# Mixing sums of blocks 4 to 9 and 12, 13 by accumulating DMA, and a rebuilt front of the last tile

## The chip, the cores and the metric

The kernel runs on one core of one Trainium2 chip. The metric is device time in microseconds. An execution of one program on one core is timed several times; the median is compared.

## The reference

The input is x (2048 tokens of 512 features, in two sequences). Two blocks follow, each as `x = x + layernorm(block(layernorm(x)))`.

```python
# block 1
res = hidden_states
h = res + mamba2(rmsnorm(res, ln1_w), ...)          # state space layer, chunks of 128
mlp = silu(rmsnorm(h, ln2_w) @ gate_w.T) * (h2 @ up_w.T) @ down_w.T     # 1792 wide
return h + mlp
# block 2: x (.., 512) is four streams of 128
x_norm = x * rsqrt(mean(x * x) + 1.19e-7)
H_res = sinkhorn_log(x_norm @ W_res.T + H_res_base)    # 4 x 4 a token, 50 iterations, tau 0.1
H_pre = softmax(x_norm @ W_pre.T + H_pre_base); H_post = softmax(x_norm @ W_post.T + ...)
H_res = (1 - g) * I + g * H_res
y = einsum(x_streams, H_pre) @ W_branch
return einsum(H_res, x_streams) + einsum(y, H_post)
```

## The kernel before

All work is in tiles of 256 tokens (NA = 8 tiles), each of CA = 2 blocks of 128 tokens, 16 blocks in all. Every engine has its own hand-written stream of instructions, tied by semaphores.

The first part (to about 330 us) does the state space layer of every tile. The second part takes 8 tiles x NJ = 14 slices of the MLP: for every slice w of NI = 112 TensorE makes gate, up and down products with weights split in a high and a low part; ScalarE makes the silu (`gate_silu`) and rounds g to its high part (`glu_high`); VectorE multiplies (`gate_up`) and makes the low part (`glu_low`). A slice is a "beat", planned at BEAT = 4.4 us.

In the gaps of the beats, and after the last beat (LAST), lies the rest of each tile. `mlp_out` sums the MLP's output with h and takes its statistics; POOL makes its scale (`out_scale`); `x1_sum` makes x1, the residual; POOL makes its scales (`x1_scales`); `streams` normalizes; TensorE transposes (L2263), ScalarE copies, TensorE multiplies by the logit weights (L2273); `logits` and `mixer_inputs` read them, ScalarE takes the exponentials (`exps`), `sinkhorn` runs 50 iterations of six small dependent operations (L1695 to L1711) and ends at L1715. Each tile is one unit (unit u is tile u). `x_pre` weights the streams for the branch product (branch transpose L2280, product L2284).

Mixing a block: ScalarE writes the branch's share (`branch_share`, L2148) into one of MX = 2 slots `mix`, then four products of streams with mixers (`product`, L2158) into one of two slots `prod`; each is added to `mix` by VectorE (`add_products`, L1847), or, for the blocks in MOVED = range(10, 13), by a DMA that POOL issues with an addition at its destination (`move_products`, `add_product`, L2063). A product waits until the addition two before it is done, an add on POOL for the one before it. Block 14 is mixed in 16 steps on VectorE itself (`mixing`, L1784). Then come statistics (`mix_stats`, L1760), POOL's scale (`mix_scale`), ScalarE's normalization (L2173), `final` (L1872) and the store. Blocks 14 and 15 (LATE) lie in place of the up weights, and end with ScalarE's `x1_again` (L2168) and two VectorE operations (L1860, L1865).

The order on each engine comes from a planner that is run when the kernel is built. It keeps a clock `now`, walks through the beats, and in the time left takes pieces from three lists: `chains` (Sinkhorn steps; a chain may step again 0.235 us after its last step, a step costs 0.112), `front` and `wide` (in that order; the last tile's front goes ahead of the chains). Each piece sets due times in `due` for TensorE, ScalarE, POOL and SyncE, which take their steps in the order of these times. Before LAST `tensor_slot` places TensorE's steps at thirds of a beat and `scalar_slot` places ScalarE's at two points of it. ADD = 4.2 us is the planned time of an add by DMA.

## Time and profile before

| | us |
|---|---|
| median of 3 runs | 958.41 (956.3 to 959.62) |
| the profiled execution | 955.84 |
| its span, first to last instruction | 954.1 |
| TensorE matmul busy | 790.3 (83%) |
| VectorE busy | 797.1 (84%) |
| ScalarE busy | 432.1 (45%) |
| POOL busy | 141.2 (15%) |
| TensorE's granted clock, mean | 0.934 |

The windows give the busy time of each engine in a stretch of the span; the waits say whom an engine stood idle for; the timeline has single instructions with their start and duration in us; the chain is the work that ended last, followed back. A line number is a line of the kernel.

### The profile page before, as it was taken

How to read it: one execution, taken by the hardware profiler on the slowest of the kernel's cores; microseconds unless marked ns; L12 is line 12 of the kernel's file. 1: busy time of each engine (PE TensorE's matmuls, PEld its weight loads, DVE VectorE, ACT ScalarE, POOL GpSimd, SP SyncE). 2: the span in 40 equal slices, each digit the busy share in tenths (PEclk: the TensorE clock that was granted, in tenths of full speed). 3: DMA queues.
4: the chain of work that ended last, by engine and by line, in shares of the span. 5: the costliest groups of instructions: out<-in, count | busy, mean ns of one | idle time of the engine just before them, and what ended most of it. 6: DMA issues, size and time to landing. Idle time of an engine off the chain costs nothing.

```text
span 954.1 us, 18048 instructions
## 1 busy us (share of the span) xinstructions
PE 790.3 (83%) x5408; PEld 706.3 (74%) x5408; DVE 797.1 (84%) x3837; ACT 432.1 (45%) x1120; POOL 141.2 (15%) x291
## 2 busy tenths in 40 slices
PE   4799999999997898999999999999999999921000
PEld 4688788788775876999998899898899899820000
DVE  6988888898786466479899799798898998999987
ACT  6446556555566444231324622732822643712453
POOL 2123223213121000100102101001011020020221
PEclk9899999999999999999999999999999999955555
DMA  9001011011024254621323222133232232101421
GB/s 338 39 24 67 1 67 66 18 48 44 22 80 186 95 153 137 204 59 57 100 68 100 87 70 101 56 103 98 56 115 93 61 103 76 45 23 23 78 55 45
DMA packets 35877, 77.71 MB, mean 81 GB/s; under 512 B 4304, under 2 KB 6992, under 8 KB 35280
## 3 DMA queue, kind: packets, MB, share of 16 engines
q1 hardware_dynamic: 34064, 73.58, 23.3%
q0 software_dynamic: 1728, 3.15, 1.9%
q8 instruction: 36, 0.59, 0.2%
q14 instruction: 49, 0.40, 0.1%
HBM read 57.31 MB, written 16.25 MB: 77 GB/s over the span
## 4 chain that ended last, share of the span: by engine, by line
PE 33%; DVE 20%; ACT 5%; DMA 3%; issue 3%; POOL 1%; SPq 0%; POOLq 0%; DVEq 0%; ACTq 0%
PE bank L170 20%; PE bank L2251 10%; DVE colv L1708 2%; DVE colv L1705 2%; DVE pm L1711 2%; DVE rowv L1698 2%; DVE pm L1701 2%; DMA down_lo_scr<-dn_lo 2%; DVE rowv L1695 2%; ACT prod L2158 2%; PE bank L2273 2%; DMA dn_raw<-in_down_w 1%; PE bank L2263 1%; DVE th L1495 1%; DVE g_lo L1503 1%
## 5 line engine op out<-in xcount | busy, mean ns | idle before, releaser
L170 PE MATMUL bank<-h_hi,up_hi 128*128 128x256 f32 x448 | 128.5, 287 | 3.8 <-DVE up_lo L1463 3.8
L170 PE MATMUL bank<-h_hi,gate_hi 128*128 128x256 f32 x448 | 127.4, 284 | 0.7 <-PEq L308 0.7
L170 PE MATMUL bank<-h_lo,up_hi 128*128 128x256 f32 x448 | 126.6, 283 | 0.0
L170 PE MATMUL bank<-h_hi,up_lo 128*128 128x256 f32 x448 | 126.6, 283 | 0.0
L170 PE MATMUL bank<-h_hi,gate_lo 128*128 128x256 f32 x448 | 125.4, 280 | 0.0
L170 PE MATMUL bank<-h_lo,gate_hi 128*128 128x256 f32 x448 | 124.9, 279 | 0.0
L2107 ACT CAST g_hi<-th 128x256 fp32r<-128x256 f32 x100 | 40.5, 405 | 136.7 <-DVE th L1495 136.7
L1079 PE MATMUL bank<-u_hi,win_hi 128*128 128x256 f32 x320 | 98.7, 308 | 3.1 <-DVE u_lo L758 1.4
L2100 ACT ACTIVATE th<-bank 128x256 f32<-128x256 f32 x100 | 38.3, 383 | 138.7 <-PE bank L170 138.5
L2251 PE MATMUL bank<-dn_hi,g_hi 128*128 128x512 f32 x224 | 90.6, 404 | 2.7 <-DVE g_lo L1503 2.7
L1079 PE MATMUL bank<-u_hi,win_lo 128*128 128x256 f32 x320 | 91.2, 285 | 0.0
L1079 PE MATMUL bank<-u_lo,win_hi 128*128 128x256 f32 x320 | 91.2, 285 | 0.0
L170 PEld LDWEIGHTS bank<-h_hi,up_hi 128*128 128x128 f32 x448 | 85.3, 190 | 7.3 <-DVE up_lo L1463 7.1
L170 PEld LDWEIGHTS bank<-h_hi,gate_hi 128*128 128x128 f32 x448 | 84.2, 188 | 5.7 <-ACT th_early L610 0.9
L2251 PE MATMUL bank<-dn_lo,g_hi 128*128 128x512 f32 x224 | 88.4, 394 | 0.0
L2251 PE MATMUL bank<-dn_hi,g_lo 128*128 128x512 f32 x224 | 87.9, 392 | 0.0
L170 PEld LDWEIGHTS bank<-h_hi,gate_lo 128*128 128x128 f32 x448 | 84.2, 188 | 4.3 <-issue 0.5
L170 PEld LDWEIGHTS bank<-h_lo,up_hi 128*128 128x128 f32 x448 | 85.7, 191 | 0.0
L170 PEld LDWEIGHTS bank<-h_hi,up_lo 128*128 128x128 f32 x448 | 85.4, 191 | 0.1
L170 PEld LDWEIGHTS bank<-h_lo,gate_hi 128*128 128x128 f32 x448 | 84.3, 188 | 0.0
L2158 ACT ACTIVATE prod<-xs,pm 128x128 f32<-128x128 f32 x232 | 73.6, 391 | 19.3 <-DMA mix<-prod 16.5
L1705 DVE TENSOR_REDUCE colv<-pm 128x8 f32<-128x32 f32 x400 | 77.0, 200 | 1.6
(232 smaller groups left out, 2125.0 us busy)
## 6 DMA issues: line engine op xcount, KB each, us to landing
dn_lo<-down_lo_scr SPq DMA_DIRECT2D x98, 256.0 KB, 2.7
x_t<-in_x SPq DMA_DIRECT2D x8, 512.0 KB, 4.5
h_scr<-h SPq DMA_DIRECT2D x8, 512.0 KB, 2.6
h2t_scr<-h2t SPq DMA_DIRECT2D x8, 512.0 KB, 2.9
h_first<-h2t_scr SPq DMA_DIRECT2D x8, 512.0 KB, 3.8
hm<-h_scr SPq DMA_DIRECT2D x8, 512.0 KB, 4.4
xs<-in_x SPq DMA_DIRECT2D x8, 512.0 KB, 4.6
gate_raw<-in_gate_w SPq DMA_DIRECT2D x1, 3584.0 KB, 17.4
```

Of the source, the lines that this page charges most:

```text
L170: ins = t_.matmul(out, wv[:, j, k * P:k * P + P], hv[:, m % 2, k, :], start=(n == 0), stop=(n == 3 * KD - 1))
L1079: ins = t_.matmul(bank[:, c * TA:c * TA + TA], wv[:, k, col:col + P], uv[:, k, :], start=(n == 0), stop=(n == 3 * KD - 1))
L1695: s.done(v.tensor_reduce(row, by_row(p4), AX.X, ALU.add))
L1698: s.done(v.reciprocal(row, row))
L1701: s.done(v.scalar_tensor_tensor(by_row(p4), row_b(u), SCALE_UP, by_row(p4), ALU.mult, ALU.mult))
L1705: s.done(v.tensor_reduce(col_v(u), by_col(p4), AX.X, ALU.add))
L1708: s.done(v.reciprocal(col, col))
L1711: s.done(v.scalar_tensor_tensor(flat_i(p4), col_b(u), 1.0 if k == SINK - 1 else SCALE_UP, flat_i(p4), ALU.mult, ALU.mult))
L2100: a.activation(th_of(i), b_gate[i % 2][:, 0:TA], ACT.Silu).then_inc(th_ready, 1)
L2107: a.copy(g_hi[:, q, :], th_of(i)).then_inc(gh_ready, 1)
L2158: ins = a.activation(prod_of(b, n)[:, ii * P:ii * P + P], xs[:, b % XS, n * P:n * P + P], ACT.Copy, scale=block_mixer(b, ii, n))
L2251: ins = t_.matmul(b_down[t][:, :], gv[:, q, t * P:t * P + P], wv, start=(j == 0 and n == 0), stop=(j == NJ - 1 and n == 2))
```

## The change

- The additions of blocks 4 to 11 go by DMA (MOVED was 10 to 12). Blocks 12 and 13 (PAIR) are made together: their products have places of their own (in the space of the up weights, one in `hm`), and the two blocks' adds by DMA alternate, each waiting only for its own block's last one.
- The last tile has a front of its own, `last_front`: the first block's sum starts after half of the last down product, POOL makes the first scale block by block (`last_out_scale`), x1 itself is transposed, since the logit weights have had their column means subtracted (`logit_weight_means` on TensorE in slice 8, `centre_logit_weights` on VectorE in slice 10), and one power instead of two stands ahead of the logits (`last_x1_scales`). The normalization of x1 comes behind. The first block's logits and the second's have a bank each.
- In all units the factor 10 and the shift go into ScalarE's exponentials, so VectorE has one operation less there, and the softmax is a chain of its own (`softmax`) beside `sinkhorn`.
- Blocks 14 and 15: block 15's products are placed as soon as the mixers are there; `final` subtracts the mean at once and does scale and addition in one operation.
- Margins: transposes of the streams are due 1.3 in place of 0.5 us after the streams, the logits 1.2 in place of 0.65 after the copy, the branch transpose 1.2 in place of 0.4, the branch product 1.1 in place of 0.4.
- In the first part one of two `rms_out(1, 1)` is gone, and the low part of w_out (`wout_low`) is made after the first decayed scores.

```diff
-                    rms_out(1, 1)
...
                         decay_scores(m, q, 0)
+                        if isinstance(m, int) and m == 0:
+                            wout_low()
...
-                return up_raw[:, n, :] if b in LATE and n >= 2 else prod[:, (shared.index(b) * 4 + n) % 2, :]
+                if b in PAIR:
+                    i = 2 * n + b - PAIR[0]
+                    return up_raw[:, 7 + i, :] if i < 7 else hm[:, 0, :]
+                return up_raw[:, n, :] if b in LATE and n >= 2 else prod[:, n % 2, :]
 
             def mix_of(b):
+                if b in PAIR:
+                    return up_raw[:, 5 + b - PAIR[0], :]
                 return up_raw[:, b - LATE[0], :] if b in LATE else mix[:, turn[b] % MX, :]
-            MOVED = range(10, 13)
+            MOVED = range(4, 12)
+            PAIR = (NBLK - 4, NBLK - 3)
...
+                    def centre_logit_weights():
+                        dve.wait_ge(wm_done, 1)
+                        means = b_lg[:, 0:NLOG].rearrange("p (o k) -> p o k", o=1).broadcast_to([P, KD, NLOG])
+                        v.tensor_tensor(wlog[:, :, :], wlog[:, :, :], means, ALU.add).then_inc(wl_ready, 1)
...
+                        out_sum(0)
+                        yield 0.65
+                        out_stats(0)
+                        yield 0.6
+                        out_sum(1)
+                        yield 0.6
+                        out_moments(0)
+                        yield 0.15
+                        out_stats(1)
+                        yield 0.65
+                        out_moments(1)
+                        yield 0.15
+                        for t in range(CA):
+                            while now[0] < due["last out scale", t] + 1.0:
+                                yield None
+                            x1(t)
+                            made[t] = now[0] + 0.75
+                            yield 0.66
+                        for t in range(CA):
+                            x1_stats(t)
+                            yield 0.62
+                        dve.wait_ge(x_stats, NBLK)
+                        v.memset(idles[:, 1:2], 0.0)
+                        for t in range(CA):
+                            v.bn_aggr(xm[:, first + t, :], x6[:, t, :]).then_inc(mom_x, 1)
+                        yield 0.2
+                        dve.wait_ge(mom_x, NBLK)
+                        v.tensor_scalar(xq[:, first:first + CA], xm[:, first:first + CA, 1], 1.0 + EPS_MHC, EPS_MHC * EPS,
+                                        ALU.mult, ALU.add).then_inc(mom_x, 1)
+                        due["last x1 scales", m] = now[0] + 0.1
+                        for t in range(CA):
+                            b = first + t
+                            if t == 0:
+                                bank_session(made[t] + 0.1, "transpose", b)
+                            else:
+                                copies["transpose", b] = bank[1]
+                                bank[1] += 1
+                                due["transpose", b] = max(made[t], due["transpose", b - 1]) + 0.1
+                            due["transpose copy", b] = max(due["transpose", b] + 1.1, due.get(("transpose copy", b - 1), 0) + 0.7)
+                            due["logits", b] = max(due["transpose copy", b] + 0.7, due.get(("logits", b - 1), 0) + WARM[0])
+                            bank[0] = due["logits", b]
+                        done = due["logits", NBLK - 1] + WARM[0] + 0.2
+                        yield 0.1
+
...
+                        scaled = due["last x1 scales", m] + 2.0
+                        if scaled + 0.8 < done:
+                            while now[0] < scaled:
+                                yield None
+                            yield from streams_now()
+                        else:
+                            wide.append([done + 1.0, streams_now()])
+                        while now[0] < done:
+                            yield None
+                        yield from logits(m)
...
                             if m < NA - 1:
-                                at = bank_session(now[0] + 0.5, "transpose", b)
+                                at = bank_session(now[0] + 1.3, "transpose", b)
                                 due["transpose copy", b] = scalar_slot(max(at + 0.5, due.get(("logits", b - 1), 0) + 0.5))
-                                bank[0] = due["transpose copy", b] + 0.65
+                                bank[0] = due["transpose copy", b] + 1.2
                                 due["logits", b] = tensor_slot(bank[0])
...
+                        zr = raw[:, :, 0:16].rearrange("p t (i j) -> p i t j", i=4)
...
+                        s.done(v.tensor_reduce(row3, zr, AX.X, ALU.max))
+                        yield 0.15
                         s.done(v.tensor_reduce(shares(smx, u), pp, AX.X, ALU.max))
                         yield 0.15
-                        s.done(v.tensor_scalar(zl4, raw[:, :, 0:16].rearrange("p t (i j) -> p i t j", i=4),
-                                               10.0, None, ALU.mult))
+                        s.wait(1)
+                        v.tensor_tensor(zl4, zr, row4, ALU.subtract).then_inc(z_in, 1)
                         yield 0.15
-                        s.wait(1)
+                        s.wait()
                         v.tensor_tensor(sm4, pp, mx.broadcast_to([P, n, 2, 4]), ALU.subtract).then_inc(sm_in, 1)
                         yield 0.15
...
                         s.done(v.tensor_reduce(col_v(u), by_col(zl4), AX.X, ALU.max))
                         yield 0.25
                         s.wait()
-                        v.scalar_tensor_tensor(flat_i(pm4), flat_i(zl4), SHIFT, col_b(u),
-                                               ALU.add, ALU.subtract).then_inc(z_in, 1)
-                        due["exps", u] = scalar_slot(now[0] + 0.3)
-                        chains.append([due["exps", u] + (0.3 if now[0] > LAST else 2.2), sinkhorn(u), (0.26, 0.145) if n == 4 else (0.235, 0.112)])
+                        v.tensor_tensor(flat_i(pm4), flat_i(zl4), col_b(u), ALU.subtract).then_inc(z_in, 1)
+                        due["exps", u] = scalar_slot(now[0] + 0.3) if now[0] < LAST else now[0] - 0.5
+                        pace = (0.26, 0.145) if n == 4 else (0.235, 0.112)
+                        chains.append([due["exps", u] + (0.8 if now[0] > LAST else 2.2), sinkhorn(u), pace])
+                        chains.append([due["exps", u] + (1.4 if now[0] > LAST else 2.4), softmax(u), pace])
...
+                    def move_pair():
+                        for b in PAIR:
+                            init_mix(b)
+                        done = {}
+                        for n in range(4):
+                            for b in PAIR:
+                                due["pair product", b, n] = max(now[0] + 0.2, free[0])
+                                free[0] = due["pair product", b, n] + 1.2
+                                due["pair add", b, n] = max(due["pair product", b, n] + 1.7, done.get(b, 0) + 0.1)
+                                done[b] = due["pair add", b, n] + ADD
+                            while due["pair add", b, n] - 1.7 > now[0]:
+                                yield None
+                        for b in PAIR:
+                            while done[b] > now[0]:
+                                yield None
+                            dve.wait_ge(pair_moved[b - PAIR[0]], 64)
+                            yield from mix_stats(b)
+
...
 
                     def final(b):
                         last[b] = len(last)
                         if b in LATE:
+                            t = now[0]
+                            dve.wait_ge(mom_f, mixed[b] + 1)
+                            v.tensor_scalar(mix_of(b), mix_of(b), fm[:, b, 0:1], None, ALU.subtract).then_inc(fin_c, 1)
+                            yield 0.45
+                            while now[0] < t + 1.2:
+                                yield None
                             dve.wait_ge(lnf, scale_steps(b) + 2)
-                            v.tensor_scalar(mix_of(b), mix_of(b), fm[:, b, 0:1], fr[:, b:b + 1],
-                                            ALU.subtract, ALU.mult).then_inc(fin_n, 1)
-                            yield 0.47
                             dve.wait_ge(x1_back, LATE.index(b) + 1)
-                            dve.wait_ge(fin_n, mixed[b] + 1)
-                            v.tensor_tensor(mix_of(b), mix_of(b), xs[:, b % XS, :], ALU.add)\
-                                .then_inc(fin, 1)
+                            dve.wait_ge(fin_c, LATE.index(b) + 1)
+                            v.scalar_tensor_tensor(mix_of(b), mix_of(b), fr[:, b:b + 1], xs[:, b % XS, :],
+                                                   ALU.mult, ALU.add).then_inc(fin, 1)
                             due["store", b] = now[0] + 0.6
-                            yield 0.6
+                            yield 0.65
...
                         now[0] += 0.335
-                        while now[0] < start + 0.95:
-                            advance(start + 0.95)
+                        while now[0] < start + (0.95 if w < NI - 1 else 0.4):
+                            advance(start + (0.95 if w < NI - 1 else 0.4))
                         glu_low(w)
                         now[0] += 0.335
                         if w < NJ:
...
-                        while now[0] < end - 0.1:
+                        while now[0] < (end - 0.1 if w < NI - 1 else end - 2.0):
...
+                    def pair_add(b, n):
+                        moved = pair_moved[b - PAIR[0]]
+                        if n == 0:
+                            pool.wait_ge(ini_ready, inits.index(b) + 1)
+                        else:
+                            pool.wait_ge(moved, 16 * n)
+                        pool.wait_ge(pair_ready, 2 * n + b - PAIR[0] + 1)
+                        pool.dma_start(mix_of(b), prod_of(b, n), accum_op=ALU.add).then_inc(moved, 16)
...
                         if b == 0:
-                            pe.wait_ge(k_in, 32)
+                            pe.wait_ge(wl_ready, 1)
...
```

## Rows read from the trace of the kernel before

**Rows 1.** Windows: busy us (x count) of each engine, clock, DMA share, GB/s
```profile
380.00:836.00 456.00, 444.70 (x3160) 412.85 (x3158) 396.98 (x2323) 180.63 (x496) 42.31 (x113) 1.00 0.28 87
836.00:857.00 21.00, 5.40 (x24) 5.05 (x24) 19.95 (x137) 3.83 (x7) 5.66 (x15) 0.54 0.06 24
867.00:904.00 37.00, 2.51 (x6) 1.37 (x6) 36.87 (x307) 15.11 (x49) 7.87 (x12) 0.50 0.31 58
904.00:938.00 34.00, 0.00 (x0) 0.00 (x0) 28.96 (x135) 15.72 (x47) 7.76 (x17) 0.50 0.28 62
```

**Rows 2.** The chain that ended last (start, us, what): an iteration alone
```profile
904.39 0.20 DVE rowv L1695
...
905.78 0.20 DVE rowv L1695
```

**Rows 3.** The chain that ended last: the last tile's front
```profile
837.97 0.74 DVE hm L1510 x2
...
847.31 1.97 PE bank L2263 x8
849.28 3.45 PE bank L2273 x16
852.81 0.24 DVE lg L1593
...
857.01 0.19 DVE pm L1685
```

**Rows 4.** Timeline of VectorE (start, us, instruction): ends of units 5, 6, 7
```profile
867.26 0.24 DVE L1715 SCALAR_TENSOR_TENSOR pm<-pm,sg,eye 128x32 f32<-128x32 f32 x1
904.00 0.25 DVE L1715 SCALAR_TENSOR_TENSOR pm<-pm,sg,eye 128x32 f32<-128x32 f32 x1
937.52 0.25 DVE L1715 SCALAR_TENSOR_TENSOR pm<-pm,sg,eye 128x32 f32<-128x32 f32 x1
```

**Rows 5.** Timeline: g's low part and the next down product; the last one
```profile
829.23 0.42 DVE L1503 TENSOR_TENSOR g_lo<-th,g_hi 128x256 fp32r<-128x256 f32 x1
...
832.04 0.40 PE L2251 MATMUL bank<-dn_hi,g_hi 128*128 128x512 f32 x1
...
835.43 0.40 PE L2251 MATMUL bank<-dn_hi,g_lo 128*128 128x512 f32 x1
```

**Rows 6.** Instructions on the tile mix, 672 to 836 us (ns min/median/max)
```profile
L1847 DVE TENSOR_TENSOR mix<-mix,prod x24: 639/681/693, 672.4 to 835.1; 128x512 f32<-128x512 f32 x24
```

**Rows 7.** Line 2063, the adds by DMA: issue (ns min/median/max) and landing
```profile
L2063 POOL DMA_DIRECT2D mix<-prod x12: 850/862/1075, 875.6 to 920.4; - x12
...
DMA to landing us min/median/max: 3.2/3.3/3.8
```

**Rows 8.** Timeline of POOL: one add by DMA, and its wait for the one before
```profile
883.48 0.87 POOL L2063 DMA_DIRECT2D mix<-prod  x1 [2.96 <-DMA mix<-prod]
```

**Rows 9.** Waits of TensorE, 380 to 836 us: total, times, longest
```profile
PE bank L2284 <- ACT xpt L2132: 4.0, 8, 1.2
PE bank L2280 <- DVE ybr L1742: 3.2, 3, 1.4
PE bank L2263 <- DVE xs L1564: 2.7, 5, 0.8
```

**Rows 10.** Timeline of VectorE near the start
```profile
34.58 0.99 DVE L752 TENSOR_SCALAR u<-x_t,mom,rr 128x512 f32<-128x512 f32 x2
35.50 1.88 DVE L784 SCALAR_TENSOR_TENSOR xbc<-xbc_tanh,xbc 128x512 f32<-128x512 f32 x3
...
41.05 1.13 DVE L843 SCALAR_TENSOR_TENSOR decay<-bank,xb_tok,mask 128x128 f32<-128x128 f32 x4 [0.28 <-ACT ecs L551]
```

**Rows 11.** Timeline after unit 7: own mixing, x1 again, last operation
```profile
937.81 4.29 DVE L1784 SCALAR_TENSOR_TENSOR up_raw<-xs,pm,up_raw 128x128 f32<-128x128 f32 x16
...
942.20 0.81 ACT L2168 ACTIVATE xs<-xs,xc,xri 128x512 f32<-128x512 f32 x1 [7.43 <-DVE up_raw L1784]
...
950.93 0.69 DVE L1865 TENSOR_TENSOR up_raw<-up_raw,xs 128x512 f32<-128x512 f32 x1
```

More of the change, by code:

```diff
@@ L1387, in mamba_mlp_mhc @@
             mix_moved = sem("mixing_products_added_by_dma")
+            pair_ready = sem("pair_mixing_products_ready")
+            pair_moved = [sem(f"pair_block{t}_products_added_by_dma") for t in range(2)]
             mx_step = sem("mixing_steps")
@@ L1676, in sinkhorn @@
                         yield
+                    def sinkhorn(u):
+                        s = Steps(dve, sink[u], 0)
+                        s.k = 3
+                        p4 = mixers(pm, u)
+                        n = unit_place(u)[2]
+                        row, col = sums(rowv, u), sums(colv, u)
                         dve.wait_ge(z_exp, u * 2 + 1)
```

227 lines of the change are left out of this document (168 added, 59 removed).

## The prediction

> **What bounds the kernel now.** I read three views in this order: the windows by stage, the ends of the Sinkhorn chains, and the chain that ended last. The windows give two regimes [rows 1]. From 380 to 836 us TensorE is busy 444.70 of 456.00 us at full clock, with VectorE at 396.98: the MLP is TensorE's, and only 12 us of it can be won by waiting less (456.0 - 444.7 = 11.3, and a little that the windows smooth over). After 836 us TensorE has nearly nothing to do, its granted clock is 0.5 (1.2 GHz), and VectorE is full: 19.95 of 21, 36.87 of 37, then 28.96 of 34 us. So the last 118 us are VectorE's: the last tile's front, 50 Sinkhorn iterations for it (unit 7), and its mixing.
>
> The last iterations run two ways. Alone, an iteration is six dependent steps, 904.39 to 905.78, so 1.39 us, though the steps are only some 0.2 us each [rows 2]: a latency that no free VectorE time shortens. 50 of them are 69.5 us. Unit 7 begins at 857.01 [rows 3] and ends at 937.52 [rows 4]: 80.5 us. The surplus of 11.0 us is other work in the same engine: until 867.26 three units run (5, 6 and 7), until 904.00 two [rows 4], and single pieces of 0.7 us (additions, statistics, finals) fall between the steps. What ends last is therefore: end of the MLP's products (835.43 + 0.40 = 835.83 [rows 5]), front 21.2 us to 857.01, unit 7 80.5 us, and 16.6 us from 937.5 to 954.1.
>
> **1. Additions of blocks 4 to 9 by DMA.** Six blocks times four are 24 additions. VectorE makes 24 of them between 672 and 836 us, at a median of 681 ns [rows 6]: 24 x 0.68 = 16.3 us of VectorE. TensorE binds there, so this buys nothing at the spot; the time goes to the waiting Sinkhorn chains. At about 0.69 us of VectorE an iteration when two chains interleave (half of 1.39, as both fit into one chain's latency), that is some 23 iterations of units 4, 5 and 6 done before the MLP ends. Unit 5 now ends at 867.26; I expect it some 10 to 15 us earlier against the tile's own clock. What this is worth on the path is only the part of the 11.0 us surplus that three chains cause (10 us at 2.07 in place of 1.39 us an iteration: 10 - 4.8 x 1.39 = 3.3 us), and unit 7 now starts earlier too, so the overlap stays about as long. I count 0 here, with bounds of -4 and +4.
>
> Its price: each addition is a POOL issue (850/862/1075 ns) and a landing after 3.2 to 3.8 us [rows 7]. POOL is busy 42.31 of 456 us [rows 1], so 24 x 0.9 = 22 us fit. Queued behind an add on POOL are the scales that the next x1 and the next normalized streams wait for; behind a product on ScalarE, which waits for the add before the last one, are the next silu and the rounding of g. The plan allows 4.3 us from add to add. The trace has 2.96 us of waiting and 0.87 us of issue, 3.83 us [rows 8], in a stretch where the down weights' transfers are over; beside them no row shows it. Bounds: 0 (landing as in the tail), and 1 us of wait for each of the 24, which the 2.4 us between g_lo's end at 829.65 and the product that needs it at 832.04 [rows 5] mostly hide. I take +1 us, range 0 to +6.
>
> **2. Margins.** Transposes are now placed 0.8 us later, branch transposes 0.8 and branch products 0.7. TensorE's waits in the MLP by releaser are 4.0 us for the copy of x_pre, 3.2 for x_pre, 2.7 for the normalized streams: 9.9 us, nearly all it waits, the longest 1.4 [rows 9]. A wait goes when the step moves past a weight product, since TensorE then works instead. Steps are placed in thirds of a beat, so the short waits go and some of the long ones remain. I take half, -5 us, bounds -9 and 0 (the later branch lets nobody wait until the chains of that tile, which lie a tile behind). With +1 from part 1 the MLP ends 4 us earlier. The move costs latency for the mixing shares only.
>
> **3. Start.** A second `rms_out(1, 1)` is gone: 0.99 us at 34.58, directly ahead of xbc's gating, for which TensorE idles [rows 10]: about -0.9. The 2.28 us of wout_lo move behind the first decayed scores. At the old place they were nearly hidden: the next instruction had to wait another 0.28 us for ecs [rows 10]. At the new place 2.28 us stand ahead of the statistics and dt of the next tile. Bounds -0.3 and +1.2; +0.2 taken. Sum -0.7.
>
> **4. Front of the last tile.** Before: sums from 837.97, transposes of the *normalized* streams from 847.31, logits read from 852.81, first normalized row sum used at 857.01 [rows 3]. After, transposes take x1 itself, since the weights are centred, and the scale comes in when logits are read. Count from 835.83. Sum 0 may start right after half of the last down product, +0; sum, statistics, sum, moments, statistics, moments are 2.8 us by the same shapes (0.6 us each, 0.15 for moments); the scale on POOL, overlapped with the second block, gives x1(0) at +3.0 and x1(1) at +3.7. Eight transposes take 1.97 us at this clock, 0.25 each [rows 3]: the first four end at +4.1, copy +0.6, then the two blocks' logit products, 3.45 us for both [rows 3], the first hidden behind nothing: +8.2. Statistics, the moments and one root run beside them (+6.5). From reading logits to the first normalized row 4.2 us pass now (852.81 to 857.01); the scaling by ten and the softmax's three steps, which become a chain of their own, take some 0.9 of it: 8.2 + 3.3 = +11.5 against 21.2. That is -9.7. Bounds: -11 (VectorE gets every slot), -6 (a POOL or ScalarE instruction of the front sits behind a mixing add or product of block 8 or 9, whose waits are up to 3 us [rows 8], once or twice). The two normalizations of x1, 0.5 us each, move behind; they come back inside unit 7.
>
> **5. Blocks 12 and 13 by DMA in pairs.** Four additions of block 13, 2.7 us, leave the solo stretch, where they delay unit 7 nearly in full. The normalizations cost 1.0 of it again, with one more of an older block. -1.5, bounds -3 and +1. The pair needs unit 6's end plus eight products, planned at 1.2 us each, and the last landing, some 16 us. Unit 6 ends 33.5 us ahead of unit 7 now [rows 4]; with unit 7 ten us earlier some 24 us are left, more if unit 6 gains too: covered. Would it not be, the finals would sit behind unit 7.
>
> **6. After unit 7.** Before: own mixing 4.29 us, then ScalarE takes x1 back at 942.20, having waited for it, and only then makes block 15's products [rows 11]; last VectorE operation 950.93 + 0.69, store until 954.1 (2.5 us). After, products start at once: 4 x 1.2 = 4.8 us, beside the own mixing. Then additions 4 x 0.6, statistics 0.7, moments 0.2, POOL 0.8 (while the centring is done), one multiply-add 0.7: 4.6 + 2.6 + 0.7 + 0.2 + 0.8 + 0.8 + waits 1.2 = 10.9, store 2.5: 13.4 against 16.6. -3.1, bounds -4.5 and -1.
>
> **Sum.** -0.7 - 4.0 - 9.7 + 0 - 1.5 - 3.1 = -19.0 us. The profiled execution took 955.84 us (span 954.1); the median of three runs is 958.41, 2.6 higher. 955.8 - 19.0 = 936.8, and with 2.6 again: 939.4 us, -2.0%.
>
> **Rivals.** (a) *The front's gain is taken back by VectorE.* VectorE is idle only 1.05 us from 836 to 857 and 0.13 us from 867 to 904 [rows 1]; if the chains of units 5 and 6 come no further ahead than now, unit 7 starts 10 us earlier into a longer stretch of three chains, and gets 1/3 more time an iteration for those 10 us. For: that full engine. Against: 16.3 us less work before, and 5 us idle in the solo stretch. Of 19 us, 5 to 6 are lost, and with MLP gain at 2 us instead of 4: 947.
> (b) *More is won*: nearly all waits of part 2 go (-9) and unit 5 ends with the MLP, so that three chains never run (-3.3): 932.
> (c) *Slower: late landings hold TensorE.* The adds now land beside the down weights' loads. A late landing holds ScalarE's product, behind it the rounding of g, then the down product. It needs more than 3.4 us (what the plan has left of 4.3) + 2.4 us (cover of g_lo) = 5.8 us from issue to land to reach TensorE, and 0.8 us beyond, so 6.6 us in each of 24, to eat all 19 us; at 7.5 us each the kernel is at 980. For: no row has an add beside these loads. Against: landings of 3.2 to 3.8.
> The issue rows show 850 to 1075 ns on POOL while VectorE is full, so VectorE did not hold POOL there. The Trainium skill (SBUF — State Buffer, Who interferes with whom) states that a VectorE operation in a 2-port mode shuts GpSimd out, so that descriptors of POOL's DMAs are written only when it ends; by that rule case (c) could come about with no slow transfer at all. The trace so far does not agree for this mix of operations.
> (d) *The change does not show*: the front waits in the queues behind adds and the rest cancels: within 3 us of 958.
>
> **Chances.** Forecast 0.57, (a) 0.22, (b) 0.12, (c) 0.05, (d) 0.04. Range: the parts' bounds give 930 to 948 for the forecast case by not letting all go one way; with (a) and (b) 929 to 951 is kept. About 0.3% (3 us) is what a measurement of this kernel can tell from no change: faster 0.91, same 0.04, slower 0.05.
>
> **What would show it.** Right: chain start of unit 7 some 11.5 us after the last down product; 80 us, give or take 3, to its last step; 13.4 us from there to the end; TensorE's waits in the MLP halved; unit 5's end within 22 us of the MLP's end; ScalarE's waits for landings in the MLP short. Wrong: beats over 4.3 us where a product waits for a landing, POOL scales late by an add, or unit 7 over 85 us.

## The result, and the profile after

The changed kernel takes 934.67 us in the median of 4 runs (932.59 to 935.89), beside 957.45 for the kernel before (four runs; the 958.41 on which the prediction stands is the median of the first three): a ratio of 0.9757, with an interval of 0.973 to 0.9784. Its profiled execution took 935.89 us, with a span of 933.8 us.

The windows of the kernel after (columns as in [rows 1]) are cut at its own last down product and its own units' ends:

```profile
380.00:827.00 447.00, 443.83 (x3172) 414.86 (x3170) 393.18 (x2348) 181.56 (x497) 66.15 (x137) 1.00 0.38 104
827.00:841.00 14.00, 5.47 (x24) 4.95 (x24) 11.66 (x61) 4.68 (x11) 5.52 (x14) 0.57 0.00 1
850.00:896.00 46.00, 2.52 (x6) 1.37 (x6) 45.64 (x374) 15.98 (x50) 9.34 (x16) 0.50 0.31 63
896.00:917.00 21.00, 0.00 (x0) 0.00 (x0) 17.90 (x92) 11.78 (x40) 6.92 (x8) 0.50 0.58 100
917.00:934.00 17.00, 0.00 (x0) 0.00 (x0) 13.67 (x39) 7.67 (x20) 5.85 (x12) 0.50 0.17 62
```

TensorE now leaves 3.2 us of 447 free in the MLP, where it left 11.3 of 456 [rows 1]. VectorE lost 16 us of additions and is as busy as before, 88% against 87%: Sinkhorn steps took the place. POOL went from 42 to 66 us. Behind the MLP VectorE is still the full engine, but the stretch in which unit 7 runs alone shrank to 21 us.

The waits of TensorE, 380 to 833 us (answer to [rows 9]):

```profile
PE bank L2486 <- DVE xs L1612: 3.8, 1, 3.8
PE bank L2469 <- issue: 1.0, 1, 1.0
PE bank L2511 <- DVE ybr L1891: 0.9, 1, 0.9
PE bank L2496 <- ACT tr L2321: 0.8, 2, 0.6
```

The first of them is the new front, behind the last down product. The others, 2.7 us and one more of 0.2, stand where 11.1 us stood: the 9.9 of [rows 9] and two more waits of 0.6. Of the three kinds in [rows 9] only 0.9 us for x_pre (`ybr`) is left; the copy of x_pre and the normalized streams are not among them.

The timeline of VectorE (start, us, instruction), to be read against [rows 2 to 5, 11]. L1527 is the product of gate and up, L1612 x1, L1729 the reading of the logits, L1833 the first normalized rows, L1862 a unit's end, L1909 a block's statistics:

```profile
379.33 0.41 DVE L1527 TENSOR_TENSOR th<-th,bank 128x256 f32<-128x256 f32 x1
...
829.85 0.70 DVE L1612 SCALAR_TENSOR_TENSOR xs<-hm,br,xs 128x512 f32<-128x512 f32 x1
...
831.00 0.78 DVE L1612 SCALAR_TENSOR_TENSOR xs<-hm,br,xs 128x512 f32<-128x512 f32 x1 [0.35 <-POOL br L2214]
...
836.64 0.39 DVE L1729 SCALAR_TENSOR_TENSOR lg<-bank,xbx,rows_sb 128x24 f32<-128x24 f32 x2
...
839.86 0.18 DVE L1826 TENSOR_REDUCE rowv<-ze 128x8 f32<-128x32 f32 x1 [1.70 <-ACT ze L2329]
...
840.39 0.19 DVE L1833 TENSOR_TENSOR pm<-pm,rowv 128x32 f32<-128x32 f32 x1
...
850.72 0.24 DVE L1862 SCALAR_TENSOR_TENSOR pm<-pm,sg,eye 128x32 f32<-128x32 f32 x1
...
895.81 0.25 DVE L1862 SCALAR_TENSOR_TENSOR pm<-pm,sg,eye 128x32 f32<-128x32 f32 x1
...
916.79 0.25 DVE L1862 SCALAR_TENSOR_TENSOR pm<-pm,sg,eye 128x32 f32<-128x32 f32 x1
917.08 1.40 DVE L1933 SCALAR_TENSOR_TENSOR up_raw<-xs,pm,up_raw 128x128 f32<-128x128 f32 x5
918.39 0.69 DVE L1909 BATCH_NORM_STATS2 f<-up_raw 128x6 f32<-128x512 f32 x1
...
919.72 0.69 DVE L1909 BATCH_NORM_STATS2 f<-up_raw 128x6 f32<-128x512 f32 x1
...
923.82 1.47 DVE L2008 TENSOR_TENSOR up_raw<-up_raw,prod 128x512 f32<-128x512 f32 x2
...
926.92 0.69 DVE L1909 BATCH_NORM_STATS2 f<-up_raw 128x6 f32<-128x512 f32 x1
...
927.75 1.40 DVE L2036 SCALAR_TENSOR_TENSOR up_raw<-xs,xri,up_raw 128x512 f32<-128x512 f32 x2
...
929.85 1.41 DVE L2029 SCALAR_TENSOR_TENSOR up_raw<-up_raw,fr,xs 128x512 f32<-128x512 f32 x2
```

And the timeline of TensorE: the last down product (it ends at 826.84), the transposes of x1 and the logit products:

```profile
826.44 0.40 PE L2469 MATMUL bank<-dn_hi,g_lo 128*128 128x512 f32 x1
830.61 2.34 PE L2486 MATMUL bank<-ident,xs 128*128 128x128 f32 x8 [3.77 <-DVE xs L1612]
832.74 1.74 PE L2496 MATMUL bank<-wlog,tr 128*128 128x24 f32 x8
834.31 1.88 PE L2496 MATMUL bank<-wlog,up_raw 128*128 128x24 f32 x8
```

With the same points of the kernel before [rows 3, 4, 5] this divides the two spans. The first point is VectorE's product of gate and up (L1495 before) that starts near 378 us, the same slice in both:

| stage, us | before | after | difference | predicted |
|---|---|---|---|---|
| start to the product near 378 | 377.5 | 379.3 | +1.8 | -0.7 |
| from there to the last down product ("MLP") | 458.3 | 447.5 | -10.8 | -4.0 |
| from there to unit 7's first rows ("front") | 21.2 | 13.6 | -7.6 | -9.7 |
| unit 7 | 80.5 | 76.4 | -4.1 | -1.5 |
| from unit 7's end to the span's end ("tail") | 16.6 | 17.0 | +0.4 | -3.1 |
| span | 954.1 | 933.8 | -20.3 | -19.0 |

The first line is no property of the change. In eleven profiled executions of kernels that share the changed first part, that product starts at 375.4 to 379.3 us, and what lies behind it repeats to about a microsecond; the executions before and after happen to lie 1.8 us apart the wrong way. Without it the stages give -22.1 us, near the -22.8 of the two medians.

### The profile page after: what moved, and what is told of

It reads as the page before. It is cut to its first block and busy times, and to the rows that moved or that the text cites. A ratio compares the mean times of both kernels' runs of the same rounds, so it can differ in the third digit from the quotient of the medians.

```text
span 933.8 us, 18064 instructions
## 1 busy us (share of the span) xinstructions
PE 791.4 (85%) x5416; PEld 710.2 (76%) x5416; DVE 783.4 (84%) x3804; ACT 432.1 (46%) x1120; POOL 171.4 (18%) x318
## 5 line engine op out<-in xcount | busy, mean ns | idle before, releaser
L1852 DVE TENSOR_REDUCE colv<-pm 128x8 f32<-128x32 f32 x400 | 74.6, 203 | 1.9
L2374 ACT ACTIVATE prod<-xs,pm 128x128 f32<-128x128 f32 x200 | 63.4, 390 | 25.3 <-DVE pm L1862 18.9
```

The lines of the kernel that those rows point to most:

```text
L1852: s.done(v.tensor_reduce(col_v(u), by_col(p4), AX.X, ALU.add))
L2374: ins = a.activation(prod_of(b, n)[:, ii * P:ii * P + P], xs[:, b % XS, n * P:n * P + P], ACT.Copy, scale=block_mixer(b, ii, n))
```

## The experiments

The kernel before was run on the same chip each time; its median is given beside each. The stages of the table above were read from each trace. The runs 1, 3, 5 and 12 share a chip, 2, 4, 6 and 7 another, 8 to 11 a third. "+39.7" says how many us behind the last down product something ends.

**1. The changed kernel again**, for scale.

> The changed kernel as it is, beside the others on the same chip: 0.976 of the kernel before, 934 to 936 us.

935.67 us (932.61 to 938.5), before 955.63, ratio 0.9797 (0.9777 to 0.9817). Stages: MLP 446.2, front 13.5, unit 7 76.4, tail 17.0. Behind the last down product the two executions are the same to 0.1 us.

**2. Adds of blocks 4 to 9 back on VectorE.**

```diff
-            MOVED = range(4, 12)
+            MOVED = range(10, 12)
```

> Undoes one part of the changed kernel: blocks 4 to 9 are added by VectorE again (10, 11 and the pair 12, 13 by DMA as in the change). Theory: TensorE binds in the MLP, so its end stays within 1 us; the 24 additions (16.3 us of VectorE) push units 4 to 6 back by about 8 iterations each, so three chains run some 7 us longer beside unit 7 (+2 to +3 us) and the pair, which starts at unit 6's end, ends behind unit 7 (+2 to +5): 939 to 943 us in place of 934.7. Rival 1, the additions were fully hidden: within 2 us of 934.7. Rival 2, VectorE's whole time is on the path: +14 to +17 us, about 950.

943.42 us (942.97 to 944.9), before 956.53, ratio 0.9856 (0.9834 to 0.9878). MLP 449.8, front 15.9, unit 7 79.8, tail 18.4. Unit 5 ends at +39.7, in place of +23.9, and unit 6 at +78.5, in place of +69.0. So these adds, counted at 0 in the prediction, are worth 8 to 9 us by the medians beside the rest of the change. By the traces it is somewhat more: 2.3 to 3.5 in the MLP and 7.2 behind it, spread over front (2.4), unit 7 (3.4) and tail (1.4).

**3. The adds by DMA alone**, in the kernel before.

```diff
-            MOVED = range(10, 13)
+            MOVED = range(4, 13)
```

> The kernel before with the additions of blocks 4 to 9 by DMA alone. Theory: with the old margins the MLP does not shorten but gets some 2 us longer (the changed kernel with old margins took 392.0 us for tiles 2 to 7 against 389.9), and the tail gains 5 to 8 us since units 5 and 6 are further when it begins: 949 to 953 us. Rival 1: my recorded price, 0 on the path: 955 to 958. Rival 2: the whole 16.3 us of VectorE: 940.

956.33 us (954.11 to 958.65, 10 runs), before 955.63, ratio 1.0 (0.9986 to 1.0014): nothing, as the recorded price of 0 had it, and 949 to 953 was missed. Unit 5 does come earlier, +15.5 in place of +31.4, and unit 6 +61.1 in place of +68.2. But MLP 459.2, front 22.6, unit 7 78.3, tail 16.7: the two microseconds that unit 7 wins are spent on the MLP and the front. TensorE's waits of that kernel:

```profile
PE bank L2280 <- DVE ybr L1742: 3.6, 5, 1.4
PE bank L2284 <- ACT xpt L2132: 2.8, 6, 0.9
...
PE bank L2251 <- issue: 1.3, 1, 1.3
```

The three waits of [rows 9] stand nearly as they were (that for the streams, 2.7, is left out here), and one of 1.3 at a down product is new.

**4. The margins undone**, in the changed kernel.

```diff
-                                at = bank_session(now[0] + 1.3, "transpose", b)
+                                at = bank_session(now[0] + 0.5, "transpose", b)
...
-                                bank[0] = due["transpose copy", b] + 1.2
+                                bank[0] = due["transpose copy", b] + 0.65
...
-                                        at = bank_session(now[0] + (0.4 if m == NA - 1 else 1.2), "branch transpose", b)
+                                        at = bank_session(now[0] + 0.4, "branch transpose", b)
...
-                                        due["branch", b] = tensor_slot(due["x pre copy", b] + (0.4 if m == NA - 1 else 1.1))
+                                        due["branch", b] = tensor_slot(due["x pre copy", b] + 0.4)
```

> Undoes the margins alone (transpose 0.5, logits 0.65, branch transpose 0.4, branch product 0.4 behind their inputs, as before). Theory: TensorE's waits in the MLP come back, from about 3 us to 9 or 10 us, and the last down product lies 5 to 7 us later; the time rises by as much, less what units 5 and 6 get done in the longer MLP (some 1 to 2 us): 938 to 941 us. Rival: the waits went because VectorE is less full and the streams come earlier, not by the margins: then the waits stay below 5 us and the time within 2 us of 934.7.

946.18 us (945.61 to 947.34), before 956.53, ratio 0.9885 (0.9864 to 0.9906). MLP 459.9, front 14.4, unit 7 77.0, tail 15.2. The time is 11 us above the changed kernel, the MLP 12 to 14 us longer. The forecast of 938 to 941 was missed. The waits of TensorE are back, that for the copy of x_pre larger than the 4.0 of before:

```profile
PE bank L2515 <- ACT xpt L2339: 6.9, 7, 1.6
PE bank L2486 <- DVE xs L1696: 2.2, 4, 1.1
```

With those not shown they are 12.8 us, 9.9 more than in the changed kernel. The other 2 to 4 us of the longer MLP stand in no line of that list, and what they are stays open.

**5. The margins alone**: the same four lines, at their new values, put into the kernel before.

> The kernel before with the margins alone (transpose 1.3, logits 1.2, branch transpose 1.2, branch product 1.1), all additions of blocks 4 to 9 still on VectorE. Theory: the margins work without the rest; TensorE's waits in the MLP fall from 12 to 4 or 5 us and tiles 2 to 7 of the MLP take 7.6 us less, as the changed kernel with additions on VectorE shows (382.3 in place of 389.9 us). Units 5 and 6 lose that time on a full VectorE, so 5 to 7 us reach the end: 950 to 952. Rival: VectorE's sum of work decides the end, and a shorter MLP gives 0 to 2 us.

950.54 us (949.79 to 952.17), before 955.63, ratio 0.995 (0.9932 to 0.9968). MLP 449.7, front 23.8, unit 7 80.6, tail 17.6. TensorE's waits:

```profile
PE bank L2280 <- DVE ybr L1742: 1.4, 2, 0.7
...
PE bank L2284 <- ACT xpt L2132: 0.3, 1, 0.3
```

The MLP is 8.6 us shorter, and 5 of them reach the end: unit 5 ends at +39.2, not +31.4. VectorE's work did not become less, and the MLP gave it less time.

Together these give the MLP (us) by the two edits. Runs 3 and 5 are the kernel before with one of them, 2 and 4 the changed kernel without one:

| | additions on VectorE | additions by DMA |
|---|---|---|
| old margins | 458.3 (before) | 459.2 (3), 459.9 (4) |
| new margins | 449.7 (5), 449.8 (2) | 447.5, 446.2 (changed kernel) |

**6. The front of the last tile as before**, on the changed kernel. The last tile goes through the ordinary front again.

```diff
-                        while now[0] < (end - 0.1 if w < NI - 1 else end - 2.0):
+                        while now[0] < end - 0.1:
...
-                    front.append([LAST - 2.0, last_front(), NA - 1])
+                    front.append([LAST + 1.4, mlp_out(NA - 1), NA - 1])
...
-                        if b in LATE:
-                            pe.wait_ge(x1_ready, b + 1)
-                        else:
-                            pe.wait_ge(xn_ready, b + 1)
+                        pe.wait_ge(xn_ready, b + 1)
```

> The last tile goes through the general front again (sums from 1.4 us after the planned end, both blocks' scale together, transposes of the normalized streams); everything else is the change's. Theory: unit 7 starts 7.6 us later against the last down product (21 in place of 13.5 us), but in these 7.6 us units 5 and 6 advance on a VectorE that is full, so unit 7 later meets fewer steps of theirs; 4 to 6 us come back on the path as lost: 938.5 to 941 us. Rival 1: all of 7.6 us is lost, 942 us or more. Rival 2, VectorE's sum of work decides and not unit 7's start: within 2 us of 934.7.

936.62 us (936.48 to 937.67), before 956.53, ratio 0.9786 (0.9766 to 0.9806): 1 to 2 us above the changed kernel. MLP 447.6, front 20.1, unit 7 76.7, tail 14.2. The forecast of 938.5 to 941 was missed; its rival 2, within 2 us, came. Unit 7 starts 6.6 us later against the last down product and the span ends 4.1 later against it. Unit 7 is as long as before (76.7 against 76.4), and 2.8 us come back in the tail: units 5 and 6 end at +19.1 and +63.7, in place of +23.9 and +69.0, so that unit 6 has ended 33.1 us ahead of unit 7 and no longer 21.0. The front is by far the largest term of the prediction, and the smallest of the four large parts in what it gives.

**7. The pair undone**: blocks 12 and 13 as before, one by DMA, one on VectorE. The same edit puts back a part of another item of the change: block 15's products are again planned behind the other blocks' additions.

```diff
-            MOVED = range(4, 12)
-            PAIR = (NBLK - 4, NBLK - 3)
+            MOVED = range(4, 13)
+            PAIR = ()
...
-                                if b in LATE:
-                                    for n in range(4):
-                                        due["product", b, n] = max(now[0] + 0.2, free[0])
-                                        free[0] = due["product", b, n] + 1.2
...
+                        if b in LATE:
+                            for n in range(4):
+                                while n < 2 and i * 4 + n - 2 not in adds:
+                                    yield None
+                                due["product", b, n] = max(now[0] + 0.2, free[0])
+                                free[0] = due["product", b, n] + 1.2
```

> Blocks 12 and 13 as in the kernel before: 12 by DMA in series with 10 and 11, 13 by additions on VectorE, and block 15's products planned after them. Theory: with unit 7 now starting 7.6 us earlier and lasting 76 us, the serial chain (12: some 16 us from unit 6's end, then 13: four additions and three passes of products) runs past unit 7's end, and what then stands behind it (13's additions, statistics, finals, block 15's products) costs 4 to 8 us: 939 to 943. Rival, my recorded price: the pair is worth 1.5 us, 936 us.

938.42 us (936.47 to 939.59), before 956.53, ratio 0.9806 (0.9783 to 0.9829): 3 to 4 us above the changed kernel. MLP 446.8, front 13.5, unit 7 77.4, tail 21.2. Undone are 1.0 us in unit 7 and 4.2 in the tail. How much of the 4.2 is the pair's is not shown: block 15's products start 9.5 us after unit 7's end here (922.91) and 0.3 after it in the changed kernel (917.08). Of block 13's four additions by VectorE one lies inside the solo stretch, as part 5 of the prediction had it for all, and three behind unit 7, at 914 to 917 us.

**8. Unit 6 with 40 iterations**, so that the pair's work comes earlier. The kernel leaves out ten of unit 6's 50 iterations, and blocks 12 and 13 do not get the reference's mixers.

```diff
-                        for k in range(SINK):
+                        its = 40 if u == 6 else SINK
+                        for k in range(its):
```

> Unit 6 (blocks 12 and 13) runs 40 in place of 50 Sinkhorn iterations, so its mixers are not the reference's; unit 7 is whole. It takes 60 small steps (about 6.9 us of VectorE at half of 1.39 us an iteration) off and ends unit 6 some 14 us earlier. Theory: unit 7 is bound by its own latency once few chains run, so its 76.4 us fall by at most 2; but the pair's statistics and finals now lie ahead of unit 7's end, and the 17.0 us behind unit 7 fall to 13.5 to 14: 3 to 5 us less in all, about 931. Rival, VectorE's sum of work decides: 6.9 us less, about 928. Rival, the pair does not stand behind unit 7: 1 us or less.

933.46 us (931.01 to 935.73), before 956.23, ratio 0.9769 (0.9744 to 0.9793). Unit 6 ends at +53.6 in place of +69.0, MLP 446.7, front 13.5, unit 7 79.1, tail 14.2. From the last down product to the end the span has 106.8 us, against 106.9 and 107.0 of the changed kernel's two traces. The tail is 2.8 us shorter and unit 7 is 2.7 us longer. The statistics (898.23, 899.39) and finals (901.54, 903.30) of blocks 12 and 13 now lie inside unit 7, and cost the same at either place. The 60 small steps that are left out give nothing at the end, so the rival of VectorE's whole sum (928) did not come, and neither did the 931 of the forecast: unit 6's steps fit between those of unit 7.

**9. Unit 7 with 40 iterations**, by the same edit with `u == 7`: here it is blocks 14 and 15 that lack ten iterations.

> Unit 7 (blocks 14 and 15) runs 40 in place of 50 iterations, so its mixers are not the reference's. An iteration alone is 1.39 us, so unit 7's span falls from 76.4 to 62.5 us. Theory: the pair (12, 13) needs until some 88 us after the last down product, which is then well behind unit 7's end (76 us), so what follows unit 7 grows from 17 to 23 us or more and only 7 to 9 us are won: 926 to 928. Rival, unit 7 alone sets the end: 13.9 us won, 921.

927.29 us (925.3 to 928.65), before 956.23, ratio 0.9694 (0.9673 to 0.9715). Unit 7 62.6, tail 23.9: of the 13.8 us that ten iterations take away, 6.9 come back. From the last down product to the end it is 100.0 us, 7.0 less. The timelines of ScalarE and of VectorE:

```profile
894.80 4.78 ACT L2365 ACTIVATE up_raw<-xs,pm 128x128 f32<-128x128 f32 x16 [0.35 <-DVE pm L1863]
901.91 2.44 ACT L2375 ACTIVATE prod<-xs,pm 128x128 f32<-128x128 f32 x8 [2.33 <-DVE pm L1863]
...
907.29 3.60 ACT L2365 ACTIVATE up_raw<-xs,pm 128x128 f32<-128x128 f32 x12
```

```profile
916.89 0.69 DVE L1910 BATCH_NORM_STATS2 f<-up_raw 128x6 f32<-128x512 f32 x1 [3.72 <-DMA up_raw<-up_raw]
```

VectorE, done with blocks 14 and 15, stands 3.72 us for the pair's adds before it can take their statistics. A part of this is the order on ScalarE: it makes four of the pair's eight products (L2365), stands 2.33 us for unit 7's end, makes block 15's (L2375), and only then the pair's other four. So a second limit stands close behind the chain of unit 7, the pair's work. How much of the 6.9 us it would take back in a better order is not shown; at the most the 3.72 us of VectorE would go (an estimate from that wait).

**10. The pair's adds planned at 3.4 us** in place of 4.2, so that the statistics stand earlier in VectorE's order.

```diff
-                                done[b] = due["pair add", b, n] + ADD
+                                done[b] = due["pair add", b, n] + 3.4
```

> The pair's adds by DMA are planned at 3.4 in place of 4.2 us each, so the planner places the pair's statistics and finals earlier in VectorE's order. Theory: in the changed kernel both statistics (0.69 us each) and finals (0.75) stand behind unit 7; placed ahead of its end they delay its last iterations by about 0.55 us each, but their scales on POOL and the normalizations on ScalarE then run beside unit 7: 0.5 to 1.5 us won, 933 to 934. Rival: VectorE waits in its order for landings that come later than planned, and unit 7 is delayed by them: 935 to 937.

934.56 us (933.98 to 935.78), before 956.23, ratio 0.9776 (0.9759 to 0.9794). The statistics did move ahead of unit 7's end, and unit 7 (77.5) pays what the tail (16.2) saves: 107.2 us from the last down product to the end, against 106.9 and 107.0. The median lies between the forecast and its rival. The timeline of VectorE in this kernel:

```profile
914.11 0.68 DVE L1909 BATCH_NORM_STATS2 f<-up_raw 128x6 f32<-128x512 f32 x1
...
915.11 0.69 DVE L1909 BATCH_NORM_STATS2 f<-up_raw 128x6 f32<-128x512 f32 x1
915.72 0.23 DVE L1862 SCALAR_TENSOR_TENSOR pm<-pm,sg,eye 128x32 f32<-128x32 f32 x1
```

**11. The table of the exponential loaded early.** In the timeline of VectorE after, one wait stands in the front: 1.70 us before 839.86, for ScalarE's exponential. ScalarE's own timeline, changed kernel:

```profile
837.47 0.81 ACT L2389 ACTIVATE mix<-mix,fs,fr 128x512 f32<-128x512 f32 x1 [3.90 <-POOL fs L2245]
838.30 1.28 ACT L2329 ACT_TABLE_LOAD   x1
839.59 0.23 ACT L2329 ACTIVATE ze<-zl 128x32 f32<-128x32 f32 x1
```

ScalarE stood idle for 3.90 us, for POOL's scale of a block's mixing, with the load in its queue behind that. In the kernel before the load stood at 849.91, directly behind the copies, beside TensorE's logit products [rows 3]. The edit puts an exponential of one column behind the last copy:

```diff
+            warm_exp = sb(st, "warm_exp", [P, 1])
...
+                        if b == NBLK - 1:
+                            a.activation(warm_exp[:, :], shiftc[:, 0:1], ACT.Exp, scale=0.0)
```

> The changed kernel plus one exponential of a single column, right behind the last copy of the last tile's transposes, so that ScalarE fetches the table of the exponential there. In the changed kernel the fetch (1.28 us, from 838.30) stands between the last tile's differences and their first exponential, and VectorE idles 1.70 us for it. Theory: unit 7 starts 1.3 to 1.7 us earlier against the last down product and the time falls by as much, 933 to 933.5 us. Rival: nothing, since unit 7's start is not what decides the end (the undone front cost only some 2 of its 7 us): then unit 7 starts earlier, but the time stays within 0.5 us.

931.97 us (929.95 to 934.08), before 956.23, ratio 0.9752 (0.9735 to 0.9768). MLP 446.9, front 12.1, unit 7 76.5; 105.5 us from the last down product to the end. In its timelines of ScalarE and of VectorE:

```profile
829.03 1.28 ACT L2324 ACT_TABLE_LOAD   x1
...
833.62 0.21 ACT L2332 ACTIVATE ze<-zl 128x32 f32<-128x32 f32 x1
```

```profile
833.86 0.19 DVE L1827 TENSOR_REDUCE rowv<-ze 128x8 f32<-128x32 f32 x1 [0.27 <-ACT ze L2332]
```

VectorE's wait fell from 1.70 to 0.27 us, and the front with it. The Trainium skill (ScalarE: Activation LUTs, What ACT_TABLE_LOAD costs) gives 1283 ns for the load, which the traces have too, and about 1.38 us of draining on top. Here the load starts 0.02 us behind the normalization ahead of it, the exponential follows 0.01 us behind the load, and removing the load from the path gave 1.4 us, not 2.7: no drain shows. The measurement decides, and the load is priced at 1.28 us.

**12. The same kernel once more**, beside the changed kernel (1) on its chip.

> The early table load again, now beside the changed kernel on one chip. Theory: 1.4 us less than the changed kernel, as its trace has unit 7 starting 12.1 in place of 13.5 us after the last down product and all that follows moved with it. Rival: no difference in time (within 0.5 us).

933.14 us (931.86 to 933.67), before 955.63, ratio 0.9759 (0.9741 to 0.9777), against 0.9797 (0.9777 to 0.9817) of the changed kernel. By the medians it is 2.5 us faster, by the traces 1.4 to 1.5 (105.5 against 106.9 and 107.0 from the last down product), both times. This is the fastest version here that does all the work.

## Why the prediction was right, and where it was not

The forecast of 939.4 us and the range of 929 to 951 held, and the sum of -19.0 us stands beside -20.3 in the traces and -22.8 in the medians. The terms did not hold so well, and that the sum came out so near is in part luck: the MLP brought 6.8 us more than forecast and unit 7 2.6 more, while front, tail and start brought 2.1, 3.5 and 2.5 less.

**Part 2, margins: the mis-sized term.** The step that failed is "I take half". -5 us was counted, within bounds of -9 and 0; alone the margins shorten the MLP by 8.6 us (5), and with the adds by DMA by 12 to 14 (4). The argument that a wait goes when the step moves past a weight product fits both runs; that thirds of a beat would leave half of the waits was a guess, and 11.1 us of waits became 2.9. But the end of the kernel does not get all of it: 5 us alone, 11 in company.

**Part 1, adds: 0 by themselves, about 8 in company.** The step "I count 0 here" is right for the kernel before (3) and wrong for this change (2). VectorE's 16 us bring unit 5 forward by 16 us in either kernel, and unit 6 by 7.1 (3 against before) and 9.5 (changed kernel against 2). In the kernel before that wins 2.2 us of unit 7, and front and MLP take it back. With the new margins the MLP ends 9 us sooner and the chains have less time beside it: without the adds by DMA unit 5 ends at +39.2 (5) and +39.7 (2), later than the +31.4 of the kernel before. That this is why the adds are worth more is argued, not shown: no run has the adds and the margins and nothing else, so the new front and the pair may have a part in it. The prediction added up parts as if each were worth the same beside any other. Its bounds of -4 and +4 for this part were too narrow by half. That the MLP itself gains 2 to 4 us from the adds once the margins are there, and loses 1 without them, is in the table of the five; which step carries it was not tried.

**The adds' price.** +1 was taken. Line 2254 of the kernel after, all 32 adds in MOVED (durations are of the issue, ns min/median/max):

```profile
L2254 POOL DMA_DIRECT2D mix<-prod x32: 855/862/1077, 666.7 to 884.0; - x32
...
  ACT prod L2374: 5.6, 3
  DVE f L1909: 1.7, 1
...
DMA to landing us min/median/max: 3.3/3.4/6.0
```

The issue is as in [rows 7]. Products on ScalarE waited for a landing 3 times, 5.6 us in all, and no wait of TensorE is put down to them. One landing did reach it: VectorE stood 1.66 us for it at the statistics of a block, the low part of g behind it was late, and so was the next product of gate and up, 6.33 us after the one before (4.24 in the beat ahead of it):

```profile
701.81 0.41 DVE L1527 TENSOR_TENSOR th<-th,bank 128x256 f32<-128x256 f32 x1
...
704.06 0.70 DVE L1909 BATCH_NORM_STATS2 f<-mix 128x6 f32<-128x512 f32 x1 [1.66 <-DMA mix<-prod]
...
708.14 0.40 DVE L1527 TENSOR_TENSOR th<-th,bank 128x256 f32<-128x256 f32 x1
```

The same beat took 5.07 us in the second execution, where the longest landing was 4.8 us and not 6.0, and there the MLP is 1.3 us shorter. So rival (c) was named at the wrong instruction: not ScalarE's product but the statistics, which stand on VectorE directly ahead of the low part of g; and once, not 24 times. By the rule of the Trainium skill that was set beside (c) (SBUF — State Buffer, Who interferes with whom), issues on POOL would have stretched under VectorE's operations in a 2-port mode; their spread of 855 to 1077 ns is that of before. Which of VectorE's operations ran in such a mode, no view shows.

**Part 4, front: -7.6 in place of -9.7.** By its own steps, from the last down product at 826.84: x1 of the first block starts at +3.0 and that of the second at +4.2 (counted 3.7); logits read at +9.8 (8.2); first rows 3.75 us later (3.3). Most of the miss, 1.6 us, lies ahead of the logits. The +3.0 was counted as x1 being there, and its own 0.70 us was left out, so the transposes start at +3.8 and not at +3.1. From there to the end of the logit products 5.6 us pass (counted 5.1), and VectorE reads them 0.45 us later still, being busy with the two normalizations of x1 and with other chains' steps. The other 0.45 us lie behind: "the softmax's three steps take some 0.9 of it" did not ask what ScalarE had in its queue, a table load of 1.28 us and a normalization of 0.81 us, of which 1.4 us stood on the path (11, 12).

What the prediction missed more is what the gain is worth: undone, 6.6 us of front cost 4.1 in the trace and 1 to 2 timed (6). So 2.5 us are taken back by the trace, half of what rival (a) said, and 5 by the medians, all of it; the start's spread of 4 us leaves open which is nearer. Its mechanism was another: it had unit 7's iterations stretched by three chains, but unit 7 is not longer for its early start (76.4 against 76.7). Units 5, 6 and the pair are what is delayed, and that comes back in the tail.

**Unit 7: 76.4 us, just outside the band of 77 to 83.** -1.5 was counted for it, -4.1 came; undone, the adds cost it 3.4 (2) and the pair, with block 15's early products, 1.0 (7). The solo stretch, 33.5 us before, is 21.0 now.

**Part 6, tail: 17.0, not 13.4, and part 5's "covered".** The failing step is the 16 us against "some 24". Unit 6 ends 21.0 us ahead of unit 7. POOL issues the pair's last add at 911.30, and it lands at 915.0 at the latest (3.7 us is the longest landing of the pair's eight): some 19 us after unit 6's end, and barely ahead of unit 7's. What was not counted is the work behind the landing, and VectorE's order has it behind unit 7: two statistics (918.39, 919.72) break the 16 own steps, ScalarE's two normalizations (1.58 us at 921.76) delay x1 again, and the two blocks' finals (1.40 us at 927.75) stand ahead of the last blocks'. These pieces of VectorE are 0.69 x 2 + 1.40 = 2.8 of the 3.6 us by which the count was short; the normalizations would be the nearest cause of the rest, which was not tried by itself. Experiment 8 shows that this is not lateness alone: put before unit 7's end, they cost unit 7 2.7 us. Experiment 10 shows the same for the statistics. The term should have been counted as VectorE's work wherever it falls.

**The start** (-0.7): the first decayed scores (L843) begin at 39.4 to 40.7 us in the changed first part and at 40.9 to 41.8 in the old one, so it is there; at 378 us it is lost in a spread of 4 us.

**What would have shown it.** Unit 5 within 22 us of the MLP's end: 23.9, narrowly no. TensorE's waits halved: more than halved. Late scales on POOL by an add: none on TensorE's list of waits.

**The other rivals.** (b), 932, had the waits right and unit 5 wrong (+23.9, not the MLP's end). The median, 934.67, lies between it and the forecast, and nearer to (b). (d) did not come.

## What to carry to other kernels

Behind a full engine, the value of a part is not its own: measure it both alone and by undoing it, since adds by DMA were worth 0 and 8 us, and margins 5 and 11, with the same edit. Where a chain of small steps and a full engine both end late, count the engine's long pieces (here statistics and finals of 0.7 us) at their full duration, whether they lie on the chain or behind it; another chain's small steps fitted between and cost the end nothing (8). When a front is shortened, read each engine's queue in it once more: a table load that had slack before may be what the shorter front waits for.

## What was not expected of the hardware

The same code takes up to 4 us more or less in its first 378 us (375.4 to 379.3 in eleven executions), while from the last down product on, two executions of one program agree to 0.1 us over 107 us. A difference of a few microseconds between two single profiled spans says little until the stages are set side by side.

An accumulating DMA of 256 KB within the on-chip memory lands in 3.3 to 3.4 us in the median, but the longest was 4.8 to 6.0 us in the executions that have adds beside the MLP, against 3.8 in the kernel before and 3.5 in experiment 2, where none lay there. Beside the one of 6.0 us ran a load of down weights and the store of a finished block, both 256 KB; which of them slows it was not tried. It shows in the same beat, near 700 us: in nine executions with that part of the kernel unchanged the beat took 5.07 to 6.33 us, and the MLP, 446.2 to 447.6 us, was shortest with the shortest of these beats and longest with the two longest.
